# A decoder layer's masked attention: scores in two row groups of TensorE, remainders taken two at a time, and output rows scaled by ScalarE

## The edit

In the masked attention alone: (1) the scores whose row maximum is taken are made of the main parts only, by two matmuls with a contraction of 32, one on partitions 0 to 31 for keys 0 to 511, the other on partitions 32 to 63 for keys 512 to 1023, for which a further DMA a head loads a copy of those keys (`kx`); (2) GpSimd subtracts the remainders of two neighbouring units in one instruction of 2,048 columns where both are its own, and `p32` and `plo` become four buffers of double width in place of eight; (3) VectorE's product that scales a head's output is replaced by eight ScalarE activations of 128 x 32, two after the exponentials of each of four units, and the reciprocal is taken two units earlier.

```diff
@@ -533,10 +533,7 @@
...
-SLEAD = 19
-ELEAD = 6
 NQK = 4
-NPR = 8
...
+PAIR = 2
@@ -563,13 +561,17 @@
...
+        SLEAD, ELEAD, NPP = 19, 6, 4
+        NPR = PAIR * NPP
+        PW = PAIR * S
...
+        kx = [sb(f"kx{j}", [2 * HD, GT], F16) for j in range(0 if causal else NQK)]
         vh = [sb(f"vh{j}", [P, ST, VW], F16) for j in range(NQK)]
-        p32 = [sb(f"p32_{j}", [P, S], F32) for j in range(NPR)]
-        plo = [sb(f"plo{j}", [P, S], F16) for j in range(NPR)]
+        p32 = [sb(f"p32_{j}", [P, PW], F32) for j in range(NPP)]
+        plo = [sb(f"plo{j}", [P, PW], F16) for j in range(NPP)]
...
+        QKS = 96 if causal else 112
@@ -676,11 +679,37 @@
...
+        def spot(u):
...
+            return u // PAIR % NPP, 0 if u % PAIR == 0 else S
...
+        def high_of(u):
...
+            j, b = spot(u)
+            return p32[j][:, b:b + width(u)].bitcast(BF16).rearrange("p (q h) -> p q h", h=2)[:, :, 1]
...
+        def lows_of(u):
...
+            j, b = spot(u)
+            if on_vector(u) or not causal and u % PAIR == 0 and not on_vector(u + 1):
+                return None
+            if not causal and u % PAIR == 1 and not on_vector(u - 1):
+                return j, 0, b + width(u)
+            return j, b, b + width(u)
@@ -697,6 +726,8 @@
...
+                    if not causal:
+                        sp.dma_start(kx[j][HD:2 * HD, :], k_dram[0].rearrange("b r t -> (b r) t")[ds(row, HD), GT:S]).then_inc(qk_in[j], 16)
@@ -827,8 +858,13 @@
...
-                        pe.wait_ge(qk_in[j], (i + n // NQK + 1) * 96)
+                        pe.wait_ge(qk_in[j], (i + n // NQK + 1) * QKS)
                     pe.wait_ge(taken, i * (HB * UH) + slot + 1)
+                    if not causal:
+                        nc.tensor.matmul(sc[slot % 2][:, 0:GT], qa[j][0:HD, qt * P:(qt + 1) * P], ka[j][0:HD, 0:GT], start=True, stop=True)
+                        nc.tensor.matmul(sc[slot % 2][:, GT:S], qa[j][HD:2 * HD, qt * P:(qt + 1) * P], kx[j][HD:2 * HD, :],
+                                         start=True, stop=True).then_inc(scored, 1)
+                        return
@@ -883,19 +919,20 @@
...
                     a, z = query_range(n, kt)
-                    high = p32[u % NPR][:].bitcast(BF16).rearrange("p (q h) -> p q h", h=2)[:, :, 1]
+                    j, b = spot(u)
+                    high, rest = high_of(u), plo[j][:, b:b + width(u)]
                     for qt in range(a // P, z // P):
-                        q = slice(qt * P, (qt + 1) * P)
+                        q = slice(qt * P - a, qt * P - a + P)
...
                         nc.tensor.matmul(out[:, qt % 4, :], high[:, q], vh[n % NQK][:, kt, :], start=first, stop=False, skip_group_check=True)
-                        mm = nc.tensor.matmul(out[:, qt % 4, 0:HD + 1], plo[u % NPR][:, q], vh[n % NQK][:, kt, 0:HD + 1],
+                        mm = nc.tensor.matmul(out[:, qt % 4, 0:HD + 1], rest[:, q], vh[n % NQK][:, kt, 0:HD + 1],
                                               start=False, stop=last_kt, skip_group_check=True)
@@ -934,10 +971,12 @@
...
+                    a, z = query_range(n, kt)
+                    j, b = spot(u)
                     for q0, q1 in chunks(n, kt):
...
-                        nc.scalar.activation(p32[u % NPR][:, q0:q1], stp[cc % 2][:, 0:q1 - q0], ACT.Exp,
+                        nc.scalar.activation(p32[j][:, b + q0 - a:b + q1 - a], stp[cc % 2][:, 0:q1 - q0], ACT.Exp,
                                              bias=bias, scale=SM).then_inc(expd, 1)
@@ -959,10 +998,28 @@
...
+                def scale_tile(i, n, qt):
...
+                    head, m = i * HB + n, n % HB
+                    if qt == 0:
+                        act.wait_ge(o_recip, head + 1)
+                        act.wait_ge(o_read, head * 2 + 4)
+                        if m == 0:
+                            act.wait_ge(o_out, i * 16)
+                    scaled = nc.scalar.activation(ost[:, qt, m * HD:(m + 1) * HD], osum[n % 2][:, qt, :], ACT.Copy, scale=rden[n % 2][:, qt:qt + 1])
+                    if qt == ST - 1:
+                        scaled.then_inc(o_scaled, 1)
...
                 def step(i, t, last):
                     late_max(i, t + ELEAD, last)
                     if within(last, t + ELEAD):
                         exps(i, t + ELEAD)
+                    if not causal:
+                        for k in SCALED:
+                            n = to_finish(i, t, k)
+                            if n is not None:
+                                for qt in SCALED[k]:
+                                    scale_tile(i, n, qt)
...
+                SCALED = {2: (0, 1), 3: (2, 3), 4: (4, 5), 5: (6, 7)}
                 steps(act, prologue, step)
+                if not causal:
+                    for qt in range(ST):
+                        scale_tile(NI - 1, HB - 1, qt)
@@ -1060,7 +1123,7 @@
...
-                    n = to_finish(i, t, SCALE)
+                    n = to_finish(i, t, SCALE if causal else 0)
@@ -1093,13 +1156,12 @@
...
                 def low(i, u):
-                    n, at, kt = keys_of(u)
-                    if on_vector(u):
+                    if lows_of(u) is None:
                         return
                     pool.wait_ge(expd, i * CS + chunks_by(u) + 2)
-                    q = slice(*query_range(n, kt))
-                    high = p32[u % NPR][:].bitcast(BF16).rearrange("p (q h) -> p q h", h=2)[:, :, 1]
-                    nc.gpsimd.tensor_tensor(plo[u % NPR][:, q], p32[u % NPR][:, q], high[:, q], ALU.subtract).then_inc(lo_g, 1)
+                    j, a, z = lows_of(u)
+                    high = p32[j][:, a:z].bitcast(BF16).rearrange("p (q h) -> p q h", h=2)[:, :, 1]
+                    nc.gpsimd.tensor_tensor(plo[j][:, a:z], p32[j][:, a:z], high, ALU.subtract).then_inc(lo_g, 1)
```

More of the change, by code:

```diff
@@ L677, in on_vector, with width, lows_by @@
             return not causal and u % UH == 4
-        def lows_before(u, vector):
-            return sum(on_vector(m) == vector for m in range(u))
-        LV, LG = lows_before(HB * UH, True), lows_before(HB * UH, False)
+        def width(u):
+            n, k, kt = keys_of(u)
+            a, z = query_range(n, kt)
+            return z - a
+        def spot(u):
[10 more added lines that the diff above has]
+            return j, b, b + width(u)
+        def lows_by(u, vector):
+            if vector:
+                return sum(on_vector(m) for m in range(u + 1))
+            return sum(lows_of(m) is not None for m in range(u + 1)) + (lows_of(u) is None)
+        LV, LG = lows_by(HB * UH - 1, True), sum(lows_of(m) is not None for m in range(HB * UH))
         def within(last, u):
@@ L815, in _ @@
                 for j in range(NQK):
-                    sp.wait_ge(qk_in[j], 96 * (NI + 1))
+                    sp.wait_ge(qk_in[j], QKS * (NI + 1))
                     sp.wait_ge(v_in[j], 16 * (NI + 1 if j < NQK - 1 else NI))
@@ L885, in values @@
                     if on_vector(u):
-                        pe.wait_ge(lo_v, i * LV + lows_before(u, True) + 1)
+                        pe.wait_ge(lo_v, i * LV + lows_by(u, True))
                     else:
-                        pe.wait_ge(lo_g, i * LG + lows_before(u, False) + 1)
+                        pe.wait_ge(lo_g, i * LG + lows_by(u, False))
                     a, z = query_range(n, kt)
-                    high = p32[u % NPR][:].bitcast(BF16).rearrange("p (q h) -> p q h", h=2)[:, :, 1]
+                    j, b = spot(u)
+                    high, rest = high_of(u), plo[j][:, b:b + width(u)]
                     for qt in range(a // P, z // P):
-                        q = slice(qt * P, (qt + 1) * P)
+                        q = slice(qt * P - a, qt * P - a + P)
                         out = ob[qt // 4]
@@ L1026, in low @@
                     dve.wait_ge(expd, i * CS + chunks_by(u) + 2)
-                    q = slice(*query_range(n, kt))
-                    high = p32[u % NPR][:].bitcast(BF16).rearrange("p (q h) -> p q h", h=2)[:, :, 1]
-                    nc.vector.tensor_tensor(plo[u % NPR][:, q], p32[u % NPR][:, q], high[:, q], ALU.subtract).then_inc(lo_v, 1)
+                    j, b = spot(u)
+                    q = slice(b, b + width(u))
+                    nc.vector.tensor_tensor(plo[j][:, q], p32[j][:, q], high_of(u), ALU.subtract).then_inc(lo_v, 1)
                 def gather(i, n):
```

## What the kernel has to compute

```python
x = layernorm(x + self_attention(x))           # causal, ALiBi
# second part: q = x, k = v = context, no projections
scores = einsum('bhqd,bhkd->bhqk', qh, kh) / sqrt(32)
scores = where(mask == 0, -1e9, scores)        # 4 x 1 x 1024 x 1024
x = layernorm(x + einsum('bhqk,bhkd->bhqd', softmax(scores), vh))
x = layernorm(x + quantised_gated_ffn(x))
```

## The kernel as it stood

| | us |
|---|---|
| median of 3 runs (lowest to highest) | 3126.15 (3125.51 to 3127.25) |
| profiled execution: time; span | 3123.28; 3121.1 |
| TensorE, VectorE, ScalarE, GpSimd busy in the span | 2634.2, 2318.2, 1762.4, 1874.1 |
| the same from 1212 to 2105 us of the span (893.0 us of the masked attention) | 884.6, 755.4, 578.2, 884.9 |

### One profiled run, no edit

One profiled execution on the slowest core, in us unless ns is written; L12 is line 12 of the kernel. 1 busy time (PEld: TensorE's weight loads), 2 busy tenths in 40 slices (PEclk: granted clock), 3 DMA queues, 4 the chain that ended last, 5 costly groups with the idle time before them and its releaser, 6 DMA issues. The chain is left out here.

```text
span 3121.1 us, 77095 instructions
## 1 busy us (share of the span) xinstructions
PE 2634.2 (84%) x24119; PEld 1431.1 (46%) x24119; DVE 2318.2 (74%) x4525; ACT 1762.4 (56%) x3255; POOL 1874.1 (60%) x1424
## 2 busy tenths in 40 slices
PE   7999478888886869999999999980999899703999
PEld 3555235555554534555555555550444344301444
DVE  8888667777775767888888888867333467697776
ACT  3444257777775435666666666654233477696333
POOL 3444479999997317999999999996100144300000
PEclk9999779999998988999999999995999999856999
DMA  8999724444445662222122131115644588797332
GB/s 305 336 334 342 267 96 134 136 126 131 135 133 169 235 202 60 53 75 66 51 80 62 49 98 50 47 54 172 214 153 158 200 278 281 258 415 282 110 126 81
DMA packets 320920, 511.28 MB, mean 164 GB/s; under 512 B 35669, under 2 KB 155221, under 8 KB 320810
## 3 DMA queue, kind: packets, MB, share of 16 engines
q1 hardware_dynamic: 317674, 503.65, 48.3%
q0 software_dynamic: 1952, 6.29, 0.6%
q10 hardware_dynamic: 1184, 0.01, 0.0%
HBM read 270.95 MB, written 194.28 MB: 149 GB/s over the span
## 5 line engine op out<-in xcount | busy, mean ns | idle before, releaser
L1102 POOL TENSOR_TENSOR cross_plo<-cross_p 128x1024 f16<-128x1024 f32 x448 | 906.6, 2058 | 73.4 <-ACT cross_p L940 69.7
L940 ACT ACTIVATE cross_p<-cross_st 128x512 f32<-128x512 f32 x1024 | 556.2, 595 | 289.1 <-PE cross_st L874 289.0
L1015 DVE CUSTOM_DVE_ANT_0 cross_junk<-cross_sc,rows 128x1024 bf16<-128x1024 f32 x512 | 619.0, 1219 | 110.5 <-PE cross_sc L835 98.2
L1102 POOL TENSOR_TENSOR self_plo<-self_p 128x1024 f16<-128x1024 f32 (+7 forms) x512 | 577.0, 1165 | 19.1 <-ACT self_p L940 18.8
L940 ACT ACTIVATE self_p<-self_st,self_strip 128x512 f32<-128x512 f32 (+3 forms) x768 | 415.3, 582 | 148.0 <-PE self_st L872 116.8
L1015 DVE CUSTOM_DVE_ANT_0 self_junk<-self_sc,self_strip 128x1024 bf16<-128x1024 f32 (+7 forms) x512 | 371.1, 752 | 140.8 <-PE self_sc L835 136.0
L869 PE MATMUL cross_st<-cross_qa,cross_ka 97*128 97x512 f16 x1024 | 390.4, 381 | 2.5 <-ACT cross_p L940 1.7
L874 PE MATMUL cross_st<-rows,idbig 128*128 128x512 f16 x1024 | 389.9, 381 | 0.0
L835 PE MATMUL cross_sc<-cross_ka,cross_qa 96*128 96x512 f16 x1024 | 311.3, 386 | 22.3 <-DMA cross_ka<-scr_k_hi 16.7
L897 PEld LDWEIGHTS cross_o<-cross_vh,cross_p 128*128 128x128 bf16 x4096 | 270.1, 97 | 75.0 <-issue 21.7
L897 PE MATMUL cross_o<-cross_vh,cross_p 128*128 128x65 f16 x4096 | 297.4, 191 | 4.6 <-POOL cross_plo L1102 4.2
(11 more groups left out here) (254 smaller groups left out, 5710.3 us busy)
## 6 DMA issues: line engine op xcount, KB each, us to landing
self_strip<-self_strips SPq DMA_DIRECT2D x68, 516.0 KB, 3.2
scr_gate<-gt_y SPq DMA_DIRECT2D x96, 256.0 KB, 2.1
v_w<-scr_gate SPq DMA_DIRECT2D x96, 256.0 KB, 4.1
scr_h<-v_w SPq DMA_DIRECT2D x96, 256.0 KB, 4.0
j_h<-scr_h SPq DMA_DIRECT2D x48, 512.0 KB, 9.6
d_o<-scr_o SPq DMA_DIRECT2D x9, 1536.0 KB
scr_up<-v_y SPq DMA_DIRECT2D x48, 256.0 KB, 4.3
j_u<-scr_up SPq DMA_DIRECT2D x24, 512.0 KB, 12.0
```

Of the source, the lines that this page charges most:

```text
L940: nc.scalar.activation(p32[u % NPR][:, q0:q1], stp[cc % 2][:, 0:q1 - q0], ACT.Exp, bias=bias, scale=SM).then_inc(expd, 1)
L1015: nc.vector.tensor_tensor_reduce(junk[slot % 2][:, 0:w], sc[slot % 2][:, 0:w], bias, 1.0, -3e38, ALU.add, ALU.max, qmax[n % 2][:, qt:qt + ...
L1102: nc.gpsimd.tensor_tensor(plo[u % NPR][:, q], p32[u % NPR][:, q], high[:, q], ALU.subtract).then_inc(lo_g, 1)
```

## A guess before measuring

GpSimd and TensorE, both full in the masked attention, were taken to bound it. From 14.2 us a head, GpSimd falls to about 13.4 and TensorE to some 13.5, about 44 us off: 3082 us, range 3045 to 3135.

## Timing with the edit

The edit hardly moved the run time (-0.28%).

The changed kernel takes 3118.3 us (median of 12, 3114.86 to 3122.01), the kernel before 3126.41 us beside it: ratio 0.9972, 95% interval 0.9963 to 0.9981. It is 8 us faster, where 44 were forecast. The profiled execution has a span of 3116.7 us.

What follows compares the result with a forecast made beforehand.

Steps and rivals of the forecast that it cites:

- GpSimd's term: Masked attention: joining saves 0.55 us and removing the product perhaps 0.2, so 14.2 becomes about 13.4 us a head, 50 us.
- TensorE's term: Masked-attention scores: concurrent row-group matmuls gain 1.7 us a head, half allowed for shape changes, leaving some 13.5 us.
- The way to the other side: Masked-attention scores: two shape changes a unit each expose a matmul's tail, losing 0.33 against 0.21 us: 3189 us; slower 0.19.
- off the path: Masked attention: ScalarE's eight added activations, at most 286 ns each, 2.3 us a head, fit in 4.5 us idle.
- GpSimd's own excess: Masked attention: GpSimd's 1024 columns take 2060 ns against 1890, put down to VectorE's work; removing the product may return 0.2 us.

## Looking back

### Why the prediction was right in direction and wrong in size

The main cause of the outcome: TensorE bounds the masked attention, and the two row-group score matmuls, though they run at once, cost TensorE a change of the array's shape before and after them. From start to start that is 84 ns in and 102 ns out, with 9 ns more at the matmul behind, some 195 ns a unit (128 rows of a head) against the 212 ns that the concurrency saves. What is left, some 17 ns over 512 units, is 8.7 us; the masked attention shrank by 9 us and the kernel by 8.

- **What bounds.** The prediction had GpSimd and TensorE both full and said that both must shrink. That held. With the joined remainders and the moved product alone, and full-array scores, the kernel took 3127.35 us against 3124.6 us of before (ratio interval 0.9986 to 1.0022), GpSimd idling 53 us; with TensorE's scores halved as well, GpSimd was full.
- **GpSimd's term** was right: 13.4 us a head forecast, and 3 x 3831 + 1923 ns is 13.4 measured. Its parts came out too: undisturbed, a joined instruction takes 3557 ns from start to start and two single ones 2 x 1853, so that joining gave 0.45 us a head of the 0.55 forecast, and before, the one instruction a head that met the product alone took 2.07 us in place of 1.89, the 0.2 forecast for its removal. It was not the bound, though. Where it was, in the kernel with half of the scores left out and no shape changes, the instructions took 3915 and 1919 ns, 13.7 us a head by their durations (13.5 from head to head, as neighbours overlap a little), and the kernel stood at 3091.6 us.
- **The step that failed** is TensorE's term. The prediction allowed half of the gain for changing between contractions of 32 and the full array, as no row showed the price, and so had TensorE at 13.5 us a head. The price was some nine tenths, and TensorE's head went from 14.2 us to 14.1. (By its own figures, 14.2 less half of 1.7, it would have been 13.35, below GpSimd and not above it; that slip is small beside the price.) It showed three times: in the starts of the changed kernel's matmuls (186 ns), in two kernels that differ only by a 64-column matmul 32 or 96 rows high (89.9 us, 176 ns a unit), and in one full-array matmul put in the pair's place, which streams as long without a change of shape: the kernel was 27 us faster than the changed one, and GpSimd was then full.
- **The way to the other side** that the prediction named, 0.167 us exposed at each change and 3189 us in all, was the right mechanism, over-sized: 84 and 102 ns. The Trainium skill, TensorEngine Tiling (Array Packing), Key Properties, says that a change of tiling mode drains TensorE; the traces agree, with 110 ns in place of 26 before the pair and 317 in place of 215 behind it.
- **ScalarE** off the path was right: its activations took 135 us of the stage, 2.1 us a head, and cost nothing that the runs show, though one takes 321 ns and not the 286 at most that the prediction gave it. The profile names the exponentials for 93 us of TensorE's waits; that is the last semaphore before the matmul, not what held it, since the same ScalarE work with full-array scores shows 10 us.
- **Not seen at all:** why the product has to leave VectorE. With it back on VectorE, beside joined remainders and row groups, the kernel took 3178.7 us, 60 us more than the change, for a 673 ns product had become 2344 ns: it ends 279 to 284 ns after a GpSimd instruction's end, so it waits for that instruction, 2.08 us in one head against 0.37 before. That the joining made the wait longer, and not only the moment at which the product comes, is argued from its being longer than a single instruction (1.85 us). The prediction had put only GpSimd's own excess, 0.2 us a head, down to this meeting. The Trainium skill, GPSIMD Engine Reference, Specifications, says that GpSimd shares its SBUF interfaces with VectorE, with contention where a VectorE instruction has two SBUF inputs; the product has two, and the trace agrees, with the rest of a GpSimd instruction as the wait. VectorE's sum of the two halves, which has one input in PSUM, takes 278 to 293 ns before and after alike.

Left open: the row groups alone, without the joined remainders, were not run, nor was an order in which the pairs of two units stand together and share the changes of shape.

### What to carry to other kernels

One lone row-group pair of 512 columns between full-array matmuls kept some 17 of the 212 ns that its concurrency gained, so price the starts on both sides of it, not the pair. By these prices a pair would pay more where the array stays in that shape for several matmuls; that was not run. Where two engines are full at once, relief of one is worth nothing by itself: find the one without a gap in the trace after, and test it by leaving its work out. Before lengthening a GpSimd instruction, look for VectorE instructions with two SBUF inputs beside it: in these traces the one that comes second waits for the end of the other.

### What the runs showed of the hardware beyond the expected

- A change of the array's shape costs nearly the same time at both clock levels: 84 and 102 ns at the higher, 95 and 108 ns at the lower, for the way in behind values matmuls and the way out behind 512 columns. The way in behind a matmul of 512 columns, read at the lower level alone, cost 140 ns.
- GpSimd waits for VectorE as VectorE does for it: a remainder of 2,048 columns took 3.60 us alone, and 4.32 us in the changed kernel or 4.58 us in the one with half of the scores when VectorE's own remainder ran beside it.
- With the two row-group matmuls of a unit apart, the granted clock, 0.73 from 1200 to 1220 us, was 0.50 (1.2 GHz) in every window read from there to 2900 us, with TensorE busy all the time. It is one execution, and what brought the clock down is not shown.
- One more matmul a unit, 32 in a pass of the loop, brought a wait of some 4 us in each pass and a clock of 0.91 to 0.97 in the windows read, where the kernel without it had a clock of 1.00 and no such wait: beside 14 us of streaming the likely source of the 121 us between 3248.1 and 3127.35 us.
